# A four-block graph network: bias row, row sum and degree diagonal moved, the last pair's normalization and low parts on VectorE

### Which function is being tuned?

```python
# block 0: a graph "convolution" that only scales rows by the row sums of three matrices
adaptive = softmax(relu(node_vec1 @ node_vec2), axis=1)
outputs = [x]
for a in (adj, adj, adaptive):
    outputs += [x * a.sum(1)[None, :, None], x * a.sum(1)[None, :, None] ** 2]
x = layernorm(x + concatenate(outputs, axis=2) @ W + b)

# block 1
A_norm = adj + eye(N)
dinv = rsqrt(A_norm.sum(0) + A_norm.sum(1) - diagonal(A_norm))
A_hat = A_norm * dinv[:, None] * dinv[None, :]
agg = einsum('nm,bmd->bnd', A_hat, x)
h = relu(batchnorm(agg.reshape(-1, D) @ W1.T + b1, g1, be1))   # statistics over all batches
out = batchnorm(h @ W2.T + b2, g2, be2)                        # and again
x = layernorm(x + out)
# blocks 2 and 3: graph convolutions with small LSTMs, Euler steps (second_half, unchanged)
```

### What does the change do?

The bias row's matmul goes ahead of the first products, into bank 3, and the four `keep_busy` matmuls there are dropped. One of four row sums of the adjacency goes to ScalarE. The diagonal matrix of `dinv` is made on ScalarE instead of VectorE, and GpSimd squares it two steps later. For the last pair `shift_of` goes ahead of the low parts of the kept weights, the second batch's normalization and both low parts of `x1` go to VectorE, and five of nine `keep_busy` matmuls are dropped. The last batch's statistics of `z` and of `o2` are read from PSUM ahead of the copies.

```diff
 # gpsimd
-                    if one:
+                    if one and q < PAIRED:
                         split_x1(q - 1, t)
...
                 if more:
                     split_x(q + 1, 0)
-                if q == 0:
-                    square_dinv()
                 if now:
                     add_bias(q, 3)
                 if more:
                     split_x(q + 1, 1)
+                if q == 0:
+                    square_dinv()
 # scalar
             exp_logits(2)
+            act.wait_ge(c_adjn, 16)
+            nc.scalar.activation(adjn[:, NT - 1, :], adjn[:, NT - 1, :], ACT.Identity, accum_out=coef[:, 0, NT - 1:NT]).then_inc(row_summed, 1)
             exp_logits(3)
             act.wait_ge(bias_spread, 1)
             for i in range(2):
-                ins = nc.scalar.copy(bias_rows[:, i, :], tile(banks[6][:], 0))
+                ins = nc.scalar.copy(bias_rows[:, i, :], tile(banks[3][:], 0))
...
                 act.wait_ge(prod_done, NT * q + t + 1)
+                if q == 0 and t == 0:
+                    act.wait_ge(row_summed, 2)
...
+            def spread_dinv():
+                act.wait_ge(rooted, 1)
+                for t in range(NT):
+                    ins = nc.scalar.activation(diag[:, t, :], ident[:], ACT.Identity, scale=dinv[:, t:t + 1])
+                ins.then_inc(dinv_spread, 1)
...
             def split_x1(q, i):
-                act.wait_ge(x1_ready, 2 * q + i + 1)
+                act.wait_ge(x1_ready, B if q == PAIRED - 1 else 2 * q + i + 1)
...
                     act.wait_ge(z_done, HT * b + h + 1)
+                    if b == B - 1:
+                        act.wait_ge(z_counted, B)
                     nc.scalar.copy(z[:, h, b, :], z_banks(q, i)[h][:]).then_inc(z_kept, 1)
...
                     split_x1(q - 1, 0)
+                if q == PAIRED:
+                    split_x1(q - 1, 1)
                 if two:
                     keep_z(q - 2, 0)
-                if one:
+                if one and now:
                     norm(q - 1, 1, range(NT))
-                if q == PAIRED:
-                    split_x1(q - 1, 1)
...
                     scale_first(q, 3)
+                if q == 0:
+                    spread_dinv()
 # vector
             logits_max(2)
+            logits_max(3)
             dve.wait_ge(c_adjn, 16)
-            nc.vector.reduce_sum(coef[:, 0, 0:2], adjn[:, 0:2, :], AX_X)
-            logits_max(3)
-            chain.link(nc.vector.reduce_sum(coef[:, 0, 2:4], adjn[:, 2:4, :], AX_X))
-            nc.vector.tensor_copy(row_sums[:], coef[:, 0, :])
+            chain.link(nc.vector.reduce_sum(coef[:, 0, 0:NT - 1], adjn[:, 0:NT - 1, :], AX_X))
+            dve.wait_ge(row_summed, 1)
+            nc.vector.tensor_copy(row_sums[:], coef[:, 0, :]).then_inc(row_summed, 1)
...
-            def spread_dinv():
...
-                dve.wait_ge(rooted, 1)
-                for t in range(NT):
-                    ins = nc.vector.tensor_scalar(diag[:, t, :], ident[:], dinv[:, t:t + 1], None, ALU.mult)
-                ins.then_inc(dinv_spread, 1)
...
                 for h in range(HT):
-                    dve.wait_ge(z_kept, HT * b + h + 1)
-                    ins = nc.vector.bn_stats(zstats[:, h, b, :], z[:, h, b, :])
+                    if b == B - 1:
+                        dve.wait_ge(z_done, HT * b + h + 1)
+                        ins = nc.vector.bn_stats(zstats[:, h, b, :], z_banks(q, i)[h][:])
+                    else:
+                        dve.wait_ge(z_kept, HT * b + h + 1)
+                        ins = nc.vector.bn_stats(zstats[:, h, b, :], z[:, h, b, :])
...
+            def norm_last():
+                q, i = PAIRED - 1, 1
+                dve.wait_ge(shift_ready, q + 1)
+                dve.wait_ge(x1_stored[i], 16 * q)
+                dve.wait_ge(x1_lo, 2 * q)
+                for t in range(NT):
+                    k = NT * i + t
+                    ins = nc.vector.tensor_scalar(x1[:, i, t, :], mix[:, q % 2, i, t, :], rstd[:, k:k + 1], shift[:, k:k + 1],
+                                                  ALU.mult, ALU.add)
+                ins.then_inc(x1_ready, 1)
+
+            def low_last(i):
+                dve.wait_ge(x1_hi, B - 1 + i)
+                nc.vector.tensor_tensor(x1l[:, i, :, :], x1[:, i, :, :], f32(x1h[:, i, :, :]), ALU.subtract).then_inc(x1_lo, 1)
...
+                if q == PAIRED:
+                    norm_last()
+                    for i in range(2):
+                        low_last(i)
                 if two:
                     count_z(q - 2, 0)
                 if now:
                     combine(q, 2)
-                if q == 0:
-                    spread_dinv()
...
+                if q == PAIRED - 1:
+                    shift_of(q)
                 for n in kept_in(q):
                     low_kept(n)
-                if now:
+                if now and q < PAIRED - 1:
                     shift_of(q)
...
-                nc.vector.tensor_copy(o2[:, par, :], banks[par][:]).then_inc(o2_kept, 1)
+                if b < B - 1:
+                    nc.vector.tensor_copy(o2[:, par, :], banks[par][:]).then_inc(o2_kept, 1)
                 nc.vector.bn_stats(ostats[:, b, :], banks[par][:]).then_inc(o2_counted, 1)
...
-            roots.ask(dve, nc.vector.tensor_scalar(scale2[:], omv[:, 1:2], EPS, None, ALU.add))
+            nc.vector.tensor_scalar(scale2[:], omv[:, 1:2], EPS, None, ALU.add).then_inc(asked, 1)
+            nc.vector.tensor_copy(o2[:, (B - 1) % 2, :], banks[(B - 1) % 2][:]).then_inc(o2_kept, 1)
+            dve.wait_ge(rooted, PAIRED + 3)
 # tensor
+            pe.wait_ge(c_w, 48)
+            pe.matmul(tile(banks[3][:], 0), ones[0:1, :], bias0[:], start=True, stop=True).then_inc(bias_spread, 1)
             pe.wait_ge(weights_ready, 1)
-            keep_busy(4, 0)
...
                     pe.wait_ge(logits_ready, NT)
-                    pe.wait_ge(ones_ready, 1)
-                    pe.matmul(tile(banks[6][:], 0), ones[0:1, :], bias0[:], start=True, stop=True).then_inc(bias_spread, 1)
+                    pe.wait_ge(bias_ready, 1)
                 if now:
                     products(q, 1)
...
                 if q == PAIRED:
-                    keep_busy(9, 4)
+                    keep_busy(4, 4)
...
-                    pe.wait_ge(bias_ready, 1)
                     keep_busy(8, 6)
...
             pe.wait_ge(z_kept, HT * B)
+            pe.wait_ge(z_counted, B)
             spread_column(0)
```

More of the change, by code:

```diff
@@ L221, in first_half @@
         bn1_ready = sem("bn1_ready")
-        r_ready = sem("r_ready")
+        r_ready, row_summed = sem("r_ready"), sem("row_summed")
         o2_done, o2_kept, o2_counted, o2_stored = sem("o2_done"), sem("o2_kept"), sem("o2_counted"), [sem("o2_stored0"), sem("o2_stored1")]
```

### What does the profiler show before the change?

How to read it: one execution, slowest core, us unless ns; L and a number is a source line. 1 busy time by engine, 2 the same in 40 slices (tenths; PEclk the granted TensorE clock), 3 DMA queues, 4 the chain that set the end, 5 groups by cost and what they waited for, 6 DMA issues and landing times.

```text
span 938.6 us, 14553 instructions
## 1 busy us (share of the span) xinstructions
PE 894.5 (95%) x4999; PEld 773.4 (82%) x4999; DVE 672.4 (72%) x1588; ACT 563.8 (60%) x1228; POOL 327.3 (35%) x533
## 2 busy tenths in 40 slices
PE   9799999989999899999999999999999999999996
PEld 6688887457778689989988898999889898978986
DVE  5889996676688766677667767776776777675744
ACT  5457675853674566477557737765774675476341
POOL 3665654740121422162045216303521432340121
PEclk9999999999999999999999999999999999999999
DMA  5322211211101101001201200120101001000000
GB/s 184 109 83 68 68 46 45 101 68 57 34 15 43 34 2 57 1 12 35 68 1 46 64 5 12 36 68 1 46 24 45 12 12 46 1 12 27 9 23 23
DMA packets 26595, 38.55 MB, mean 41 GB/s; under 512 B 3333, under 2 KB 12422, under 8 KB 26010
## 3 DMA queue, kind: packets, MB, share of 16 engines
q1 hardware_dynamic: 26088, 36.05, 11.6%
q10 hardware_dynamic: 434, 1.57, 0.5%
HBM read 21.89 MB, written 15.73 MB: 40 GB/s over the span
## 4 chain that ended last, share of the span: by engine, by line
PE 49%; DVE 11%; ACT 8%; POOL 7%; issue 4%; ACTq 0%; DVEq 0%; POOLq 0%
PE psum L141 14%; PE psum L143 13%; PE psum L142 13%; PE psum L1828 2%; PE psum L1829 2%; PE psum L1832 2%; ACT gate L1403 2%; POOL out_rstd L1336 1%; DVE in_h L1566 1%; ACT raw L1434 1%; POOL node_l L1354 1%; DVE x L1598 1%; ACT x L1434 1%; POOL x_rstd L1336 1%; ACT gate L1406 1%
## 5 line engine op out<-in xcount | busy, mean ns | idle before, releaser
L1403 ACT ACTIVATE gate<-psum,gate_bias 128x256 f32<-128x256 f32 (+2 forms) x296 | 143.5, 556 | 67.4 <-PE psum L1832 55.6
L141 PE MATMUL psum<-in_h,wih_h 128*128 128x256 f32 (+2 forms) x312 | 106.7, 342 | 8.8 <-DVE in_l L1570 5.0
L143 PE MATMUL psum<-in_h,wih_l 128*128 128x256 f32 (+2 forms) x312 | 103.6, 332 | 0.0
L142 PE MATMUL psum<-in_l,wih_h 128*128 128x256 f32 (+2 forms) x312 | 103.0, 330 | 0.0
L141 PEld LDWEIGHTS psum<-in_h,wih_h 128*128 128x128 f32 x312 | 59.0, 189 | 21.2 <-DVE in_l L1570 8.7
L1370 POOL TENSOR_TENSOR gate<-in_h,in_l 128x512 f32<-128x512 f32 x14 | 17.9, 1303 | 158.4 <-DVE in_l L1570 158.4
L1406 ACT ACTIVATE gate<-cell 128x512 f32<-128x512 f32 (+2 forms) x80 | 40.3, 503 | 49.6 <-DVE cell L1554 39.2
L1551 DVE TENSOR_TENSOR gate<-gate 128x256 f32<-128x256 f32 (+2 forms) x48 | 24.1, 501 | 59.7 <-ACT gate L1403 59.6
L141 PE MATMUL psum<-e_h,shared 128*128 128x384 f32 x180 | 62.1, 345 | 2.2 <-POOL e_l L1385 2.0
L142 PEld LDWEIGHTS psum<-in_l,wih_h 128*128 128x128 f32 x312 | 59.1, 189 | 5.1 <-issue 0.2
L143 PEld LDWEIGHTS psum<-in_h,wih_l 128*128 128x128 f32 x312 | 58.9, 189 | 4.6
(11 more groups left out here) (389 smaller groups left out, 2900.1 us busy)
## 6 DMA issues: line engine op xcount, KB each, us to landing
x_spill<-x SPq DMA_DIRECT2D x30, 256.0 KB, 2.0
xt<-in_x_t_dram SPq DMA_DIRECT2D x16, 256.0 KB, 2.6
raw<-x_spill SPq DMA_DIRECT2D x16, 256.0 KB, 2.9
o_spill<-xt SPq DMA_DIRECT2D x14, 256.0 KB, 2.0
xt<-o_spill SPq DMA_DIRECT2D x14, 256.0 KB, 3.4
x<-x_spill SPq DMA_DIRECT2D x14, 256.0 KB, 3.4
out_dram<-raw SPq DMA_DIRECT2D x14, 256.0 KB, 2.3
raw<-in_adj_t_dram ACTq DMA_DIRECT2D x1, 1024.0 KB, 9.0
```

What stands on the lines that cost most here:

```text
L141: pe.matmul(dst, lh, rh, start=start, stop=False, **kw)
L142: pe.matmul(dst, lh, rl, start=False, stop=False, **kw)
L143: return pe.matmul(dst, ll, rh, start=False, stop=stop, **kw)
L1403: nc.scalar.activation(gate[q][:, 0:n], banks[GATE_BANK[q]][:, 0:n], ACT.Tanh if q == 2 else ACT.Sigmoid, bias=gate_bias[:, p - 1, q:q + 1 ...
```

### How fast was the old version?

| | before |
|---|---|
| time, median of 3 (lowest to highest) | 942.03 us (939.39 to 942.44) |
| profiled execution: time, span | 940.35 us, 938.6 us |
| mean granted TensorE clock | 0.994 of full speed |
| busy share of the span: TensorE, VectorE, ScalarE, GpSimd | 95%, 72%, 60%, 35% |
| first pass, setup and slot 0, until the second slot's first sum starts on VectorE | 0 to 35.6 us |
| first pass, until the first batch norm's statistics are merged (L750) | to 163.5 us |
| second pass, until VectorE's last step (L783) ends | to 201.4 us |
| `second_half` | from 201.9 us |

### What was expected?

The prediction took VectorE to set the pace of setup and slot 0; 3.6 us there and 2.0 us in the last pair summed to 5.6 us, from 942.0 to 936.4 us, range 933.0 to 939.8 us.

### Faster or slower?

Run time stayed within half a per cent, down by 0.49%.

| | before | after |
|---|---|---|
| time, median of 7 (lowest to highest) | 941.36 us (939.39 to 942.81) | 936.76 us (934.27 to 938.52) |
| ratio, 95% interval | | 0.9951 (0.9933 to 0.9968) |
| profiled execution: span, mean granted clock | 938.6 us, 0.994 | 933.3 us, 0.990 |
| VectorE's first sum starts | 17.15 | 14.98 |
| second slot's first sum starts | 35.62 | 31.64 |

The change saved 4.6 us by the medians and 5.3 us by the two profiled executions. By the profiled executions the first half alone became 6.66 us shorter; the second half, in which nothing was changed, was 1.4 us longer.

A forecast was written before the change was run, and what follows sets the result against it.

The forecast's parts named there:

- Setup and slot 0: Start of the first half, paced by VectorE: shorter by 3.6 us together, with the following slots simply starting earlier.
- this term: VectorE's first sums in slot 0: second sum, held by the second tile's products, at 17.7 instead of 19.05, 1.3 us.
- The diagonal: Slot 0: making the diagonal on ScalarE, idle there, takes 2.4 us off VectorE.
- The term given back: Slot 0: GpSimd's later steps give back about 0.1 us.
- The last pair: Last pair of the first pass, with its statistics: 2.0 us saved together.
- the aggregation: Last pair's first aggregation on TensorE, at 152.82 before after waiting for GpSimd's low part: starts 1.6 us sooner.
- the last statistics: Last pair: statistics straight from PSUM save 0.4 us more; the delayed copies stay hidden under the batch norm's chain.
- the earlier normalization: Last pair: shift no longer waits behind the kept low parts, so normalization on ScalarE starts 0.9 us sooner.
- the low part: Last pair: VectorE does the low part in 0.7 us where GpSimd took 1.3.
- The end of the second pass: Before the boundary: VectorE finishes 0.6 us sooner, but TensorE's sixteen idle matmuls run until 201.54, so this brings nothing.
- The forecast rival: First tiles: without four early fillers TensorE's clock rises later, costing 9 to 12 us, about 947 us; chance of slower 0.03.
- The step that failed: Second half, behind the boundary: untouched, should keep its length, so time saved ahead of it comes off the end.

### Why was the prediction right?

**The main cause.** VectorE's path from the first weighted sum to the second slot set the pace of the first pass, and the change shortened it: the second slot's first sum starts at 31.64 us instead of 35.62, and the later slots carry this lead to the boundary, 6.66 us ahead with the last pair's part. The boundary is the point that all engines reach before the second half. With the setup and slot 0 parts alone it came 4.26 us ahead (197.64 for 201.90); with the other parts alone 2.84 us, of which 0.46 us was there already at the second slot's first sum, from a setup that hadn't been changed.

**Setup and slot 0** were forecast to bring 3.6 us. They brought 3.98 us at the second slot's first sum, and 4.3 us when that slot's statistics were asked for. The forecast let the second tile's products hold the second sum until 17.7; it began at 16.87, straight behind the first, since TensorE's clock was up at 14.4 us (from there on products took 0.34 us that had taken 0.52). So this term was too small by 0.8 us: 2.2 us, not 1.3. Part of that is luck. In the profiled execution of the kernel before, the clock rose only at about 16.1 us; in another execution with the same setup it was up by 13.9 us, and there the first sum started 0.45 us sooner (16.70 for 17.15). The diagonal was forecast at the 2.4 us that it takes on VectorE, with 0.1 us given back by GpSimd's later steps. With the diagonal back on VectorE and GpSimd's square back in its place, the second slot's first sum came 18.44 us after the first sum instead of 16.66, so the move was worth 1.8 us. The term given back was too small: GpSimd's square, moved behind its other steps, ran beside a small instruction of VectorE and stretched it from 0.16 to 1.08 us, and 0.54 us of that was lost.

**The last pair** was forecast at 1.6 us for the aggregation and 0.4 us for the last statistics. The aggregation gained 1.20 us (the 0.9 us of the earlier normalization and the 0.6 us of the low part, from which the forecast was made up, are 1.5 and not 1.6): the normalization started 0.87 us sooner and VectorE's low part took 0.6 us less than GpSimd's, but the split on ScalarE waited 0.31 us for VectorE to normalize the second batch, which had two kept low parts ahead of it (143.86 to 144.88). The second batch's aggregation gained 0.46 us more, which was not in the sum: before, it had to wait for GpSimd's second low part, until 155.94 us. The statistics gave 0.48 us. Together 2.1 us for a forecast 2.0; from there to the boundary the lead grew by another 0.24 us, 0.13 us of it until the second pass began and 0.11 us behind its last product.

**The end of the second pass** was forecast to bring nothing, since TensorE's sixteen fillers (matmuls whose results nobody reads) end later than VectorE. So it was, but for 0.11 us: VectorE was ready 0.7 us ahead of them. With twelve fillers the second half began 4.01 us after their start, for 4.49 us with sixteen.

**The forecast rival**, that without the early fillers the clock would rise later and cost 9 to 12 us, did not happen. The clock was up at 14.4 us, with the fillers put back into the changed kernel at 14.1, and there the first sum was 0.75 us later. The moment differs from execution to execution: 13.9, 14.1 and about 16.1 us in three with the fillers, 14.4 to 15.6 us in five without.

**The step that failed** is that the second half should keep its length. It took 736.7 us before and 738.1 us after. In the profiled pair a first half gained 6.66 us for 5.6 and a second half gave 1.4 us back, so that 5.3 us were saved. That the median, 936.76 us, fell so near the forecast 936.4 is luck in part: the kernel before had a median of 941.36 us this time instead of the 942.0 from which the forecast starts, and the saving by the medians was 4.6 us. The median execution of the changed kernel spanned 935.0 us, 1.7 us more than the profiled one; where in it that time lay, no trace shows. What goes with the longer half is the granted clock: after idle gaps of TensorE near 110 and 140 us into the half it was at the lower of its two levels (1.2 GHz for 2.4) for longer. Its loss, (1 - clock) x 3 us summed over stretches of 3 us, was 5.13 us for 3.42. In eight profiled executions of eight kernels this loss was 3.42 us in the four whose second half took 736.5 to 736.7 us, and 5.10 to 5.13 us in the four where it took 737.9 to 738.2. In the one further execution of the changed kernel with a mean clock of 0.994 the span was 931.8 us, which is just its first half of 195.2 and the old second half of 736.6. Of seven executions of the changed kernel this was the only one that was not over that sum by more than 0.7 us; of 45 of the kernel before, taken later, 35 were not over theirs (938.5) by more, but of the seven timed together with the changed kernel only three. With the diagonal and its square put back it was seven of ten. With the boundary moved back to 201.18 by fillers alone the second half took 736.6 us in the profile, but six of ten executions were longer than that. So the clock is shown as the carrier of the loss; whether the changed kernel meets the low clock more often, which so few executions suggest but don't show, and if so why, by the moment at which its gaps fall or by something else, stays open. The Trainium skill's "TensorE: Matmul & The Clock Gate", section "Part 1: The HAM clock gate (the "warmup" mystery)", says that the activity monitor runs free of the kernel's start, so that the same kernel meets it in different phases. The trace agrees insofar as the same gap of 3.22 us was followed by matmuls of 2.23 us in one kernel and 3.78 us in the other.

### What carries over to other kernels?

When one engine's program order sets the pace of a start-up stage, count each instruction that can leave it in full, then look at what the moved work will run beside, steps of VectorE beside instructions of GpSimd above all; here 2.4 us of moved work was worth 1.8. At a boundary of all engines find out which one comes last before shortening another: fillers that nobody needs can be it. Where a kernel has idle gaps of TensorE, compare first the granted clock behind each of them in both traces, as the same gaps can cost more in one execution than in another, here by 1.7 us.

### What did the runs show of the hardware?

- The clock's low stretches behind gaps differ between kernels with the same instructions. By profiled execution the second half took 736.5 to 736.7 us when it began at 197.64, 198.61, 201.18 and 201.90 us, and 737.9 to 738.2 us when it began at 194.96, 195.24, 196.00 and 199.06 us: two levels, and not in the order of the starting times. The low clock's loss was 3.42 us in each of the first four, and 5.10 to 5.13 us in the others, but not in the same places: near 114 and 140 us into the half, or near 114 us alone for longer, or near 114 us and near 30 us (at 30 us six of the eight had none).
- A low clock need not cost anything. In slot 1 of the changed kernel TensorE idled 3.12 us, and of its next products those until about 38 us ran at the low clock (granted clock 0.74 from 32 to 38 us). With the setup and slot 0 parts alone it idled 3.06 us at the same place and the clock stayed at 1.00. The low clock made VectorE begin the slot's first small step on the statistics 0.7 us later (14.62 for 13.91 us after the slot's first sum), but that step took 0.63 us for 1.34, as in both it ended only when GpSimd's instruction beside it did: 15.25 us after the first sum in either kernel.
- A small two-input step of VectorE beside a two-input instruction of GpSimd can last until that one ends. The 128x8 subtraction of 0.16 us ended at 27.72 us, GpSimd's square at 27.68; the step before it ended at 26.71, GpSimd's instruction at 26.68. Where the square came a little earlier against VectorE, as with the setup and slot 0 parts alone, it was the next step, L119, that took 1.01 us.
- Four 128x128 scalings took VectorE 2.43 us beside a busy GpSimd, ScalarE 1.27 us, and a like group on VectorE (the last pair's normalization, two scalars instead of one) 1.11 us with GpSimd idle. The shortest of the four took 0.27 us; two lasted until about the end of an instruction of GpSimd (25.06 us for 24.96, 26.29 for 26.21). So most of the 2.4 us that the change took off VectorE was not its own work.
